# A fused Flamingo layer pair: the first attention with scores in row tiles, another mask, other sums

**Profile.** One profiled execution on the slowest core, in us unless ns is written; L12 is line 12 of the kernel. 1 busy time (PEld: TensorE's weight loads), 2 busy tenths in 40 slices (PEclk: granted clock), 3 DMA queues, 4 the chain that ended last, 5 costly groups with the idle time before them and its releaser, 6 DMA issues. The chain is left out here.

```text
span 420.7 us, 7909 instructions
## 1 busy us (share of the span) xinstructions
PE 328.5 (78%) x2543; PEld 231.2 (55%) x2543; DVE 296.5 (70%) x839; ACT 209.8 (50%) x548; POOL 239.0 (57%) x261
## 2 busy tenths in 40 slices
PE   4668897878675499900999999963459999999995
PEld 3345565546453366900999999953336635454443
DVE  3597999998887898350488656624954988776853
ACT  2679878786652064000555555633116728465342
POOL 5256787776582647773075667750698891333300
PEclk9989989998997599955899999995558999999998
DMA  9999800000000001113710001007000000000001
GB/s 162 275 338 241 131 3 1 2 2 2 1 2 2 0 25 48 51 51 106 174 42 27 30 31 38 27 17 199 1 0 2 2 1 0 2 2 26 26 1 52
DMA packets 38435, 22.51 MB, mean 54 GB/s; under 512 B 8770, under 2 KB 36074, under 8 KB 38394
## 3 DMA queue, kind: packets, MB, share of 16 engines
q1 hardware_dynamic: 35690, 17.57, 18.1%
q0 software_dynamic: 2272, 4.24, 3.1%
q10 hardware_dynamic: 432, 0.20, 0.2%
HBM read 14.12 MB, written 8.33 MB: 53 GB/s over the span
## 5 line engine op out<-in xcount | busy, mean ns | idle before, releaser
L915 ACT ACTIVATE hs<-bank,w_now 128x128 f32<-128x128 f32 x156 | 44.6, 369 | 66.1 <-PE bank L986 66.1
L893 POOL DMA_INDIRECT tokens_y<-xs,to_i x39 | 49.0, 1255 | 39.3 <-DVE xs L1164 24.6
L345 POOL TENSOR_TENSOR pr<-sc,smx 128x512 f32<-128x512 f32 x32 | 33.4, 1044 | 29.5 <-DVE smx L680 29.5
L548 PE MATMUL bank<-k,q 128*128 128x512 f32 x64 | 37.5, 672 | 11.4 <-ACT k L419 9.6
L986 PE MATMUL bank<-xsT,w_now 128*128 128x128 f32 x312 | 45.3, 290 | 0.9 <-DVE xsT L1158 0.7
L1651 PE MATMUL bank<-f_w1T,f_xs 128*64 128x512 f32 x192 | 44.7, 600 | 0.6 <-ACT f_xs L1433 0.3
L1153 DVE TENSOR_SCALAR w_now<-w_all 128x1156 f32 x39 | 30.1, 771 | 18.0 <-DVE xs L1164 17.0
L986 PEld LDWEIGHTS bank<-xsT,w_now 128*128 128x128 f32 x312 | 39.5, 198 | 4.6 <-DVE xsT L1158 3.1
L886 POOL DMA_INDIRECT slots_x<-x2n,slot_i x32 | 33.5, 1048 | 14.6 <-issue 9.4
L996 PE MATMUL bank<-w_now,hs 128*128 128x128 f32 x312 | 41.3, 275 | 0.3 <-ACT hs L915 0.3
L996 PEld LDWEIGHTS bank<-w_now,hs 128*128 128x128 f32 x312 | 38.1, 192 | 0.5 <-ACT hs L915 0.5
(11 more groups left out here) (274 smaller groups left out, 742.7 us busy)
## 6 DMA issues: line engine op xcount, KB each, us to landing
slots_x<-empty SPq DMA_DIRECT2D x3, 845.0 KB, 13.5
xs<-slots_x SPq DMA_DIRECT2D x3, 780.0 KB, 8.6
w_all<-in_L_ffn_Wfc SPq DMA_DIRECT2D x8, 256.0 KB, 6.0
w_all<-in_L_ffn_Wproj SPq DMA_DIRECT2D x8, 256.0 KB, 5.9
X<-in_x SPq DMA_DIRECT2D x4, 256.0 KB, 4.2
ctx_tok<-in_ctx SPq DMA_DIRECT2D x4, 256.0 KB, 4.6
mask_i<-in_mask_BxSxS_ik SPq DMA_DIRECT2D x2, 512.0 KB, 7.0
xT<-tokens_y SPq DMA_DIRECT2D x4, 256.0 KB, 4.6
```

What stands on the lines that cost most here:

```text
L345: pool.tensor_tensor(pr[:, u % 2, bi, :, :], sc[:, bi, :, :], smx[:, bi, :].unsqueeze(2).to_broadcast([P, NJ, S]), ALU.subtract).then_inc( ...
L548: pe.matmul(bank[4 + bi][:, :].rearrange("p (i k) -> p i k", k=S), q2[:, u % 2, bi, :], k8[:, u % 2, :, S * bi:S * bi + S], start=True, st ...
L893: pool.indirect_dma_start(b.tokens_y, bass.IndirectOffsetOnAxis(ap=to_i[:, j:j + 1], axis=0), xs[:, j, 0:D], None, bounds_check=2 * TOK - ...
L915: mm = act.activation(hs[:, j % 2, c, :], bank[2 + j % 2][:, P * c:P * c + P], ACT.Gelu_apprx_tanh, bias=w_now[:, j % 3, W_B + c:W_B + c + 1])
```

**Starting point.**

| | us |
|---|---|
| kernel, median of 3 runs | 422.24 |
| the profiled execution, its own time | 422.39 |
| its span | 420.7 |
| first masked score to last one (the attention loop) | 18.4 to 119.5 |
| last copy of router logits out of PSUM | 136.95 |
| busy between 80 and 95 us (15 us): PE / DVE / ACT / POOL | 11.96 / 14.17 / 12.42 / 11.74 |
| POOL idle until the third unit's statistics | 8.69, up to 17.83 |
| ranking of the last six tiles, five operations | 134.00 to 136.92 |

**Task.**

```python
q = split_heads(layernorm(x) @ Wq.T + bq); k = split_heads(ctx @ Wk.T + bk); v = split_heads(ctx @ Wv.T + bv)
scores = einsum('bhqd,bhkd->bhqk', q, k) / sqrt(8)
scores = where(mask[:, None] == 0, -1e9, scores)
probs = softmax(scores, axis=-1)
out = einsum('bhqk,bhkd->bhqd', probs, v).transpose(0, 2, 1, 3).reshape(B, S, D)
x = x + tanh(g_xattn[0]) * (out @ Wo.T + bo)
# then a mixture of experts, a gated cell and a ternary feed-forward, each of them untouched
```

**Modification.** Heads stand in four row tiles of 32 rows (r); in each tile, one of the two query copies (a2) and one of the two key copies (ah) pick out each head. One matmul per batch and tile uses 32 rows, and a unit's scores fill four banks at once, a bank for each tile with all four batches. The mask is a minimum on VectorE against the unscaled scores, and the scale moves into the exponential. The sums over keys come from TensorE, with a stationary side of ones; ScalarE inverts them as exp(-ln), and one product on VectorE scales the finished heads, in place of a division of all the probabilities. The mask is loaded in three parts; VectorE converts the first, GpSimd the rest. GpSimd also applies the normalisations and adds the output bias to X; VectorE copies the transposed x out of PSUM. Fewer banks are used: transposes, projections and logits share bank 0.

```diff
-    QK = 2 + NJ
+    QK = 4
 # TensorE: scores
-            def scores(u, bi):
-                pe.wait_ge(s.qk, QK * u + QK)
...
-                pe.matmul(bank[4 + bi][:, :].rearrange("p (i k) -> p i k", k=S), q2[:, u % 2, bi, :], k8[:, u % 2, :, S * bi:S * bi + S],
-                          start=True, stop=True).then_inc(s.sc_mm, 1)
+            def scores(u):
+                pe.wait_ge(s.qk, QK * u + QK)
+                pe.wait_ge(s.v_copy, 2 * u + 2)
+                ge(pe, s.smin, NG * u)
+                for bi in range(UB):
+                    for r in range(NG):
+                        g = slice(32 * r, 32 * r + 32)
+                        mm = pe.matmul(bank[4 + r][:, P * bi:P * bi + P].rearrange("p (a k) -> p a k", a=2),
+                                       q2[g, u % 2, bi, :, :].rearrange("p a q -> p (a q)"),
+                                       k2[g, u % 2, :, S * bi:S * bi + S], start=True, stop=True)
+                mm.then_inc(s.sc_mm, 1)
+            def sums(u):
+                pe.wait_ge(s.pt_copy, NG * u + NG)
+                for a2 in range(2):
+                    for r in range(NG):
+                        mm = pe.matmul(bank[3][32 * r:32 * r + 32, 0:UT].rearrange("p (b q) -> p b q", b=UB), ones32[:, a2, :],
+                                       pt[:, r, :, a2, :], start=a2 == 0, stop=a2 == 1)
+                mm.then_inc(s.den_mm, 1)
 # TensorE: the new order of a step
+                if 2 <= step < U + 2:
+                    project_out(step - 2)
+                if before:
+                    transpose_probs(step - 1, 1)
+                if 3 <= step:
+                    transpose_x2(step - 3)
+                if later:
+                    transpose_x(step + 1)
+                if now:
+                    scores(step)
...
+                if before:
+                    transpose_probs(step - 1, 2)
+                if 3 <= step:
+                    router(step - 3)
+                if before:
+                    transpose_probs(step - 1, 3)
+                if later:
+                    project(step + 1)
+                if before:
+                    sums(step - 1)
+                    attend(step - 1)
...
+                if now:
+                    transpose_probs(step, 0)
+                if later:
+                    values(step + 1)
 # VectorE
-                dve.scalar_tensor_tensor(sc[:, bi, :, :], bank[4 + bi][:, :].rearrange("p (i k) -> p i k", k=S), SCALE0,
-                                         maskf[:, UB * u + bi, :].unsqueeze(1).to_broadcast([P, NJ, S]),
-                                         ALU.mult, ALU.min).then_inc(s.smin, 1)
-                dve.tensor_reduce(den[:, par, r], pr[:, par, bi, :, :], AX_X, ALU.add).then_inc(s.ssum, 1)
-                dve.reciprocal(rec[:, par, r], den[:, par, r]).then_inc(s.rec, 1)
+                dve.tensor_tensor(sc[:, r, :, :, :], bank[4 + r][:, :].rearrange("p (b a k) -> p b a k", b=UB, a=2),
+                                  maskf[:, UB * u:UB * u + UB, :].unsqueeze(2).to_broadcast([P, UB, 2, S]), ALU.min).then_inc(s.smin, 1)
+            def normalise(u):
+                dve.wait_ge(s.pv_mm, u + 1)
+                dve.wait_ge(s.den_inv, u + 1)
+                ge(dve, s.wo_mm, u - 1)
+                dve.tensor_tensor(aT[:, u % 2, :], bank[1][:, 0:UT], inv[:, :], ALU.mult).then_inc(s.at_done, 1)
+                if step == U + 2:
+                    dve.wait_ge(s.lg_copy, U)
                     rank(slice(4, RANKED))
 # ScalarE
+            def inverse_sums(u):
+                act.wait_ge(s.den_mm, u + 1)
+                act.activation(den[:, :], bank[3][:, 0:UT], ACT.Ln).then_inc(s.den_ln, 1)
+                act.wait_ge(s.den_ln, u + 1)
+                ge(act, s.at_done, u)
+                act.activation(inv[:, :], den[:, :], ACT.Exp, scale=-1.0).then_inc(s.den_inv, 1)
 # GpSimd
-            def divide(u, bi):
-                pool.wait_ge(s.rec, UB * u + bi + 1)
-                pool.tensor_tensor(pr[:, u % 2, bi, :, :], pr[:, u % 2, bi, :, :],
-                                   rec[:, u % 2, NJ * bi:NJ * bi + NJ].unsqueeze(2).to_broadcast([P, NJ, S]), ALU.mult).then_inc(s.probs, 1)
+            def mask_rest(i):
+                pool.wait_ge(mask_rest_in[i], 32)
+                bs = slice(UB if i == 0 else NB // 2, NB // 2 if i == 0 else NB)
+                pool.tensor_scalar(maskf[:, bs, :], mask_i[:, bs, :], 0.0, -BIG, ALU.is_equal, ALU.mult).then_inc(s.maskb_rest, 1)
+                pool.wait_ge(s.maskb_rest, 2 * i + 1)
+                pool.tensor_scalar(maskf[:, bs, :], maskf[:, bs, :], BIG, MASKED, ALU.add, ALU.add).then_inc(s.maskb_rest, 1)
```

More of the change, by code:

```diff
@@ L238, in attention @@
         head = sb("head", [P, H0])
-        half = sb("half", [P, 2])
-        pair = sb("pair", [P, NJ])
+        odd = sb("odd", [P, 2])
+        upper = sb("upper", [P, 2])
         bias_q = sb("bias_q", [P, 2])
-        bias_k = sb("bias_k", [P, NJ])
+        bias_k = sb("bias_k", [P, 2])
         mask_i = sb("mask_i", [P, NB, S], I32)
@@ L254, in attention @@
         xT = sb("xT", [P, 2, UT])
[L255 to L263, removed]
+        q2 = sb("q2", [P, 2, UB, 2, S])
+        k2 = sb("k2", [P, 2, 2, UT])
+        smx = sb("smx", [P, NG, NJ])
+        sc = sb("sc", [P, NG, UB, 2, S])
+        pr = sb("pr", [P, 2, NG, UB, 2 * S])
+        pt = sb("pt", [P, NG, UB, 2, S])
+        v32 = sb("v32", [P, 2, UB * NG, 2, VW])
+        ones32 = sb("ones32", [P, 2, 32])
+        den = sb("den", [P, UT])
+        inv = sb("inv", [P, UT])
         aT = sb("aT", [P, 2, UT])
-        res = sb("res", [P, 2, D])
+        better = sb("a_better", [P, (RANKED - 4) * E * E])
+        tie = sb("a_tie", [P, (RANKED - 4) * E * E])
         wr_sb = sb("wr_sb", [P, E])
@@ L279, in tokens, with masks @@
                 sp.dma_start(ctx_tok[:, 4 * q:4 * q + 4, :], cf[:, 4 * q:4 * q + 4, :]).then_inc(ctx_in[q], 16)
+            def masks(bs, sem):
+                for hh in range(2):
+                    sp.dma_start(mask_i[S * hh:S * hh + S, bs, :], b.mask[bs, :, :].rearrange("b q k -> q b k")).then_inc(sem, 16)
             tokens(0)
@@ L283, in _ @@
                 sp.dma_start(cols[:, i:i + 1], bias.rearrange("(p a) -> p a", a=1)).then_inc(s.cols_in, 16)
+            masks(slice(0, UB), s.mask_in)
             sp.dma_start(w_nat[:, 3, :], b.wo).then_inc(s.wo_in, 16)
-            for hh in range(2):
-                sp.dma_start(mask_i[S * hh:S * hh + S, :, :], b.mask.rearrange("b q k -> q b k")).then_inc(s.mask_in, 16)
             sp.dma_start(tg[:, 0:2], b.g_xattn.partition_broadcast(P)).then_inc(s.gates_in, 16)
@@ L290, in _ @@
             tokens(1)
+            masks(slice(UB, NB // 2), mask_rest_in[0])
             sp.dma_start(wr_sb[:, :], b.wr).then_inc(s.wr_in, 16)
             tokens(2)
+            masks(slice(NB // 2, NB), mask_rest_in[1])
             tokens(3)
@@ L331, in rstd0, with apply0, add_bias @@
                 pool.tensor_tensor(rs[:, par, :], ve[:, par, :], half_c[:, 0:2], ALU.pow).then_inc(s.rs0, 1)
+            def apply0(u):
+                par = u % 2
+                pool.wait_ge(s.rs0, u + 1)
+                ge(pool, s.xT_mm, u - 1)
+                for i in range(2):
+                    pool.tensor_scalar(xn[:, par, i, :], X[:, 2 * u + i, :], mv[:, par, i, 0:1], rs[:, par, i:i + 1],
+                                       ALU.subtract, ALU.mult).then_inc(s.xn0_pool, 1)
+            def add_bias(u):
+                pool.wait_ge(s.bob_done, 2)
+                if u < 2:
+                    pool.wait_ge(s.xn0, 2 * u + 2)
+                else:
+                    pool.wait_ge(s.xn0_pool, 2 * (u - 2) + 2)
+                xs = X[:, 2 * u:2 * u + 2, :]
+                pool.tensor_tensor(xs, xs, bo_bc[:, :].unsqueeze(1).to_broadcast([P, 2, D]), ALU.add).then_inc(s.with_bias, 1)
             def rstd1(u):
@@ L353, in _ @@
             rstd0(0)
+            one(pool.memset(v32[:, :, :, :, :], 0.0))
             rstd0(1)
+            one(pool.memset(ones32[:, :, :], 0.0))
+            for ah in range(2):
+                for a2 in range(2):
+                    at = 16 * ah + 8 * a2
+                    one(pool.memset(ones32[S * ah:S * ah + S, a2, at:at + DK], 1.0))
+            mask_rest(0)
             rstd0(2)
+            apply0(2)
+            one(pool.memset(empty[:, :, :], 0.0))
+            one(pool.memset(empty[:, :, TO:TO + 1], NOWHERE))
@@ L360, in _, with tables @@
             for step in range(U + 2):
[L361 to L369, removed]
-                if step < U:
-                    subtract_max(step, UB - 1)
+                if 1 <= step <= U:
+                    subtract_max(step - 1, 3)
+                if step + 3 < U:
+                    rstd0(step + 3)
+                    apply0(step + 3)
+                if 2 <= step:
+                    rstd1(step - 2)
+                if step < U:
+                    subtract_max(step, 0)
+                if 2 <= step:
```

(275 more changed lines are left out.)

255 lines of the change are left out of this document (84 added, 171 removed).

**After the run.** The kernel now needs 2.7% less time.

The kernel takes 411.15 us (median of 4 runs, 409.43 to 411.77) against 422.43 us before: ratio 0.9729, 95% interval 0.9693 to 0.9765, so 11.3 us faster. The profiled execution has a span of 407.7 us, before 420.7.

The account below looks back on a forecast made before the run. The prediction took VectorE to bound the attention loop. From 422.2 us it took 17 us for the loop and added 6 us given back, making 411; empty loop ends might give 1 or 2 us more; forecast 410 us, range 397 to 420.

Parts of the forecast that it names:

- the gain of the loop: Attention loop: 7.75 steps, each 2.25 us shorter, were to save 17 us.
- the loss at the start: Before the first subtraction: GpSimd's mask conversion of 11 us was to cost 3 to 4 us.
- What bounded the loop before: Steady attention loop: VectorE bounds it, busy 14.17 of 15 us, with a step of four units at 13.0 us.
- The new step: Attention loop: a step takes 10.8 us, above 9.5 us of work, as scores and VectorE wait for each other.
- Work taken off VectorE: Attention loop: VectorE loses an estimated 3 to 4 us a step, leaving about 9.5 us of work.
- The row tiles: Scores on TensorE: tiles expected to overlap partly; if not, 14 us a step and 431 us; slower in all had 0.10.
- the strongest way to a slower kernel: TensorE in the loop: no overlap of row tiles plus 4 us of sums, kernel at 431 us; slower had 0.10.
- The second fear: TensorE in the loop: eight sums of 256 columns add 4 us a step, part of the 431 us case.
- a late mask load: Start: the conversion's second half waits for this load, ahead of the first subtraction; 3 to 4 us given back.
- The drain: End of attention: ranking behind the last logits costs 2 us; the missing division and added logarithm about cancel.
- The ranking behind the last logits: End of attention: the ranking of the last six tiles now stands behind the last logits, 2 us given back.

**Why the total was right and its two main terms were not.**

The forecast was 410 us, the measured time 411.15. That is luck, two errors that cancel: the gain of the loop was forecast as 17 us and is 29.1 us, the loss at the start was forecast as 3 to 4 us and is 15.3 us. The main cause of the outcome is that VectorE lost work that had set the length of a step: the step of the attention loop fell from 13.0 to 9.3 us on the mean, 29.1 us over the loop, and a conversion of the mask that was put ahead of the first unit's work in GpSimd's queue took about half of it back.

- **What bounded the loop before.** The prediction named VectorE, busy 14.17 of 15 us. That holds. With VectorE making the sums over the keys and their reciprocals again, everything else as changed, the loop took 93.7 us instead of 71.9 and the kernel 435.8 us (one run). Some 4 of these 21.8 us may be a lower granted clock of TensorE in two of the steps.
- **The new step.** It was forecast as 10.8 us, from the belief that scoring four banks at once would make TensorE and VectorE wait for each other. This step of the prediction failed; the 10.8 us stood there without a sum. Only the first two steps are that long (10.8 and 10.5 us). Then the fullest queue sets the step: it takes 9.97 us twice where GpSimd is full (19.46 of 20 us), and 8.3 to 8.7 us at the end, where TensorE is nearly full (18.95 of 20). With GpSimd's bias addition of 0.73 us left out, the first kind fell to 9.31 us, the second kind not at all; with 1.64 us more of TensorE's work a unit, the second kind rose to 10.25 us.
- **Work taken off VectorE.** I had 3 to 4 us a step. VectorE was busy for 43.5 of 45 us between 50 and 95 us before, where a step took 13.4 us, which makes 12.9 us of work in each. After the change it was busy for 16.65 of 20 us between 60 and 80 us, 8.3 us of a 9.97 us step: 4.6 us less. A part that I had not counted is told in the last section.
- **The row tiles.** They were expected to overlap partly, and their failure to was the strongest way to a slower kernel, with 14 us a step and 431 us. They overlap: 1.17 us a unit against 4 x 1.13 us before. With the tiles one after another the unit took 2.81 us, the step 10.25 and the kernel 421.7 us (one run). So the gain of the loop needed TensorE's part too: without the overlap, TensorE bounds the loop. It needed GpSimd's part as well, by a sum that no run tested: GpSimd is full at 9.97 us a step without the division of the probabilities, and the division had been 4.3 us a step. The second fear, 4 us for the sums on TensorE, was 1.07 us a unit.
- **The start.** The prediction had the conversion of the mask on GpSimd at 11 us, and it took 12.9 us; that term was nearly right. It then let all but 3 to 4 us of it pass under other work, and blamed the rest on a late mask load. Both failed. GpSimd's queue ran from 14.6 to 35.3 us with next to no gap, while the first maximum lay ready at 19.6 us and the second half of the mask was never waited for. With the conversion moved to VectorE, and nothing else, the first subtraction came at 21.4 instead of 35.3 us and the kernel took 395.5 us, 15.6 less. GpSimd had been idle for 8.7 us before the change, up to 17.8 us, but only some 3 us of the conversion could fall there, as the load of its part was awaited until 14.6 us.
- **The drain.** The ranking behind the last logits was put at 2 us, the rest of the drain at nothing. The whole drain grew by 1.6 us, near the forecast, but again as a sum of two. From the last copy of logits to the expert stage went from 1.4 us (136.95 to 138.3) to 4.6 us (121.57 to 126.1), 3.2 us more. From the last subtraction to that copy went from 15.9 to 14.3 us, 1.6 us less. The two copies, before and then after:

```profile
136.95 0.17 DVE L703 COPY lg<-bank 128x16 f32<-128x16 f32 x1
```

```profile
121.57 0.17 DVE L757 COPY lg<-bank 128x16 f32<-128x16 f32 x1 [1.12 <-PE bank L559]
```

**What to carry to other kernels.**

When work moves to an engine that is idle on the mean, look at what stands behind it in that engine's queue: an operation that is needed only from the fifth unit on may hold up the first. Here half the gain of a rebuilt loop was lost to four instructions, none of which the first unit needed. Taking them off that engine gave it back, 15.6 us of the kernel; the mere move to a later place in the same queue was not run. Price the steps of a loop by the fullest queue of the new split and only then by chains of waits; and when a forecast total comes out right, compare its terms all the same.

**What the runs showed of the hardware.**

The mask conversion is two operations with one input each, and GpSimd took 3.64 us for the first of them over 1,024 elements a lane, 3.56 ns for each; its subtraction with two inputs took 1.04 us for 512, 2.0 ns for each. VectorE made the same 1,024 in 0.94 us and the second operation in 1.42 us (GpSimd 3.65), in the run with the mask on VectorE:

```profile
24.09 0.94 DVE L713 TENSOR_SCALAR maskf<-mask_i 128x1024 f32<-128x1024 int32 x1
25.06 1.42 DVE L715 TENSOR_SCALAR maskf<-maskf 128x1024 f32<-128x1024 f32 x1
```

The Trainium skill, "GPSIMD Engine Reference", 4.1 Engine selection, calls operations with one input roughly line-rate on GpSimd and those with two about two times slower than VectorE; here the ones with one input are the slow ones, 3.9 and 2.6 times slower than VectorE, and the measurement decides.

Some of VectorE's operations stretch while GpSimd works. Before the change the update of X had two inputs in SBUF. It took 1.04 us beside a subtraction on GpSimd and 0.48 us with GpSimd idle, in the timeline of the kernel before:

```profile
84.42 1.04 POOL L345 TENSOR_TENSOR pr<-sc,smx 128x512 f32<-128x512 f32 x1 [1.08 <-DVE smx L680]
...
84.71 1.04 DVE L699 SCALAR_TENSOR_TENSOR X<-res,tg,X 128x256 f32<-128x256 f32 x1
...
130.56 0.48 DVE L699 SCALAR_TENSOR_TENSOR X<-res,tg,X 128x256 f32<-128x256 f32 x1
```

After the change one of the two inputs comes from PSUM, and the operation takes 0.48 us beside two subtractions that ran on GpSimd:

```profile
70.78 2.04 POOL L375 TENSOR_TENSOR pr<-sc,smx 128x512 f32<-128x512 f32 x2
...
71.17 0.48 DVE L742 SCALAR_TENSOR_TENSOR X<-bank,tg,X 128x256 f32<-128x256 f32 x1 [0.20 <-PE bank L631]
```

The normalisation of x2, which left VectorE, had taken 0.60 us for a pair alone and 1.46 us beside GpSimd. This is a part of VectorE's relief that I had not counted. The Trainium skill, "GPSIMD Engine Reference", 8. Key points, says that GpSimd shares its SBUF interfaces with VectorE, with contention when an instruction of VectorE is in a 2-port mode or has two inputs in SBUF. The rows of the update of X agree with the second case; the normalisation has one tensor as its input, and no run tells whether it was in such a mode. No run took this effect apart by itself.

A thing left open: a unit's scores in row tiles one after another took 2.81 us for 4,096 columns, while the same number in passes of 512 columns over all rows had taken 4 x 1.13 us. Something besides the overlap of row tiles made the narrow passes cheaper, and no run tells what.
